# Residual by an identity product, identity products in the waits and a norm in runs, in the second attention of a fused Perceiver layer

### What is the reference?

```python
x = x + cross_attention(context, context, layernorm(x))      # 16 heads of 8
x = x + latent_attention(layernorm(x))
x = x + experts(layernorm(x))                                # top 2 of 8, width 352

def latent_attention(x):                                     # 8 heads; with 32 rows each row sees all 32 keys
    c_kv, c_q = x @ W_dkv, x @ W_dq                          # 32 and 64 wide
    query_c, key_c, value = (c_q @ W_uq), (c_kv @ W_uk), (c_kv @ W_uv)
    query_r, key_r = pope(c_q @ W_qr, angles), pope(x @ W_kr, angles)
    scores = (query_c . key_c + query_r . key_r) * (64 + 32) ** -0.5
    return (softmax(scores) @ value) @ W_out

def pope(x, angles):
    mu1, mu2 = split(softplus(x), 2)
    return concatenate([mu1 * cos - mu2 * sin, mu1 * sin + mu2 * cos])
```

### Which lines change?

The residual of the second attention is made on TensorE, as one more product (identity times the X tile) added into the output's PSUM, and ScalarE copies the sum to X; VectorE is left with the statistics. The rotation of pair 1 moves from GpSimd to VectorE, softplus(2) behind the scores of pair 0. TensorE gets more identity products: 14 behind project_out, 8 and 4 where 6 and 5 were, and 14, 14 and 18 ahead of the outputs of pairs 4, 5 and 6. The sums of the norm of tiles 0 to 11 are made a pair earlier, and its rows in runs of four tiles around the last pair's steps in place of one run of twelve.

```diff
--- before.py
+++ after.py
@@ -367,7 +367,7 @@
                 g.tensor_tensor(TT[:, n % 2, :, 1, 0:16], MC[:, :, 0, :], MS[:, :, 1, :], ALU.subtract).then_inc(b["rot"], 1)
                 g.tensor_tensor(TT[:, n % 2, :, 1, 16:32], MS[:, :, 0, :], MC[:, :, 1, :], ALU.add).then_inc(b["rot"], 1)
             for n in range(PAIRS):
-                if n >= 1:
+                if n >= 2:
                     rotated(n)
                 blocks(n)
             def gather(t):
@@ -501,6 +501,9 @@
                     a.wait_ge(b["pt"], n)
                 a.activation(SE[:, :, :, :].rearrange("p s r m -> p (s r m)"), SD[:, :, :].rearrange("p m k -> p (m k)"),
                              ACT.Exp, scale=(DH + DR) ** -0.5).then_inc(b["se"], 1)
+            def summed(n):
+                a.wait_ge(b["o"], n + 1)
+                a.activation(X[:, 2 * n:2 * n + 2, :], summed_rows, ACT.Copy).then_inc(b["x2"], 1)
             def copied(n):
                 a.wait_ge(c["turned"], n + 1)
                 a.activation(xeT[:, 512 * n:512 * n + 512], bank[(n + 1) % 4][:, :], ACT.Copy).then_inc(c["xeT"], 1)
@@ -529,9 +532,13 @@
                 if n == PAIRS - 1:
                     root_inverse(a, AT_3, 3, 0, LATE)
                 if n == PAIRS:
-                    for m in range(3):
-                        copied(m)
+                    copied(0)
+                if 0 <= n - 1:
+                    summed(n - 1)
+                if n == PAIRS:
+                    copied(1)
             root_inverse(a, AT_3B, 4, LATE, T)
+            copied(2)
             copied(3)
             a.wait_ge(in_moe, 16 * 3)
             a.wait_ge(c["totals"], 1)
@@ -686,16 +693,18 @@
                     v.wait_ge(b["ms"], n)
                 v.scalar_tensor_tensor(out=SPL[:, :, :, :].rearrange("p g a d -> p g (a d)"), in0=LG[:, :, :], scalar=LINEAR,
                                        in1=qkv[:, :, 1, :], op0=ALU.min, op1=ALU.max).then_inc(b["sp"], 1)
-            def rotate_first():
-                v.wait_ge(b["sp"], 1)
+            def rotate_first(n):
+                v.wait_ge(b["sp"], n + 1)
                 halves = SPL[:, :, :, :].rearrange("p g a d -> p (g a) d")
                 full = [128, 36, 16]
+                if n >= 1:
+                    v.wait_ge(b["rot"], 2 * n)
                 v.tensor_tensor(MC[:, :, :, :].rearrange("p g a d -> p (g a) d"), halves, bc(cosT[:, :].unsqueeze(1), full), ALU.mult).then_inc(b["mc"], 1)
                 v.tensor_tensor(MS[:, :, :, :].rearrange("p g a d -> p (g a) d"), halves, bc(sinT[:, :].unsqueeze(1), full), ALU.mult).then_inc(b["ms"], 1)
-                v.wait_ge(b["mc"], 1)
-                v.wait_ge(b["ms"], 1)
-                v.tensor_tensor(TT[:, 0, :, 1, 0:16], MC[:, :, 0, :], MS[:, :, 1, :], ALU.subtract).then_inc(b["rot"], 1)
-                v.tensor_tensor(TT[:, 0, :, 1, 16:32], MS[:, :, 0, :], MC[:, :, 1, :], ALU.add).then_inc(b["rot"], 1)
+                v.wait_ge(b["mc"], n + 1)
+                v.wait_ge(b["ms"], n + 1)
+                v.tensor_tensor(TT[:, n, :, 1, 0:16], MC[:, :, 0, :], MS[:, :, 1, :], ALU.subtract).then_inc(b["rot"], 1)
+                v.tensor_tensor(TT[:, n, :, 1, 16:32], MS[:, :, 0, :], MC[:, :, 1, :], ALU.add).then_inc(b["rot"], 1)
             def normalise(n):
                 v.wait_ge(b["pv"], n + 1)
                 v.reciprocal(inv[:, :, :, :], weighted[:, :, :, 128:132]).then_inc(b["inv"], 1)
@@ -726,42 +735,45 @@
                 if n >= 1:
                     v.wait_ge(b["pv"], n)
                 v.transpose(PTb[:, :, :, :].rearrange("p s r q -> p (s r q)"), SE[:, :, :, :].rearrange("p s r m -> p (s r m)")).then_inc(b["pt"], 1)
-            def residual2(n):
-                v.wait_ge(b["o"], n + 1)
-                own = X[:, 2 * n:2 * n + 2, :]
-                v.tensor_tensor(own, summed_rows, own, ALU.add).then_inc(b["x2"], 1)
+            def summed_stats(n):
                 v.wait_ge(b["x2"], n + 1)
                 for s in range(2):
                     v.bn_stats(ST[:, 2 * n + s, :], X[:, 2 * n + s, :]).then_inc(x2_stats, 1)
             def normalise_x2(first, last):
                 for t in range(first, last):
                     v.tensor_scalar(xe[:, t, :], X[:, t, :], mean[:, t:t + 1], rstd[:, t:t + 1], ALU.subtract, ALU.mult).then_inc(c["xe"], 1)
-            for n in range(-2, PAIRS + 1):
+            for n in range(-2, PAIRS):
                 if 0 <= n - 1:
                     normalise(n - 1)
-                if n + 2 < PAIRS:
+                if n + 2 < PAIRS and n != 0:
                     softplus(n + 2)
-                if n == -2:
-                    rotate_first()
-                if n == PAIRS - 1:
+                if n < 0:
+                    rotate_first(n + 2)
+                if n == 1:
+                    shifts(2, EARLY, T)
+                if 0 <= n:
+                    turn_scores(n)
+                    centred_scores(n)
+                if n == 0:
+                    softplus(2)
+                if 0 <= n - 1:
+                    turn_sums(n - 1)
+                if 0 <= n:
+                    turn_probs(n)
+                if 0 <= n - 1:
+                    summed_stats(n - 1)
+                if n == PAIRS - 2:
                     v.wait_ge(x2_stats, LATE)
                     norm_sums(v, AT_3, 0, LATE)
-                if n == 1:
-                    shifts(2, EARLY, T)
-                if 0 <= n < PAIRS:
-                    turn_scores(n)
-                    centred_scores(n)
-                if 0 <= n - 1:
-                    turn_sums(n - 1)
-                if 0 <= n < PAIRS:
-                    turn_probs(n)
-                if 0 <= n - 1:
-                    residual2(n - 1)
-                if n == PAIRS - 1:
-                    v.wait_ge(rstd_ready, 4)
-                    normalise_x2(0, LATE)
+            v.wait_ge(rstd_ready, 4)
+            normalise_x2(0, 4)
+            normalise(PAIRS - 1)
+            turn_sums(PAIRS - 1)
+            normalise_x2(4, 8)
+            summed_stats(PAIRS - 1)
             v.wait_ge(x2_stats, T)
             norm_sums(v, AT_3B, LATE, T)
+            normalise_x2(8, LATE)
             v.wait_ge(rstd_ready, 5)
             normalise_x2(LATE, T)
             n = [0]
@@ -1071,16 +1083,17 @@
                 t.wait_ge(b["s"], min(n + 2, PAIRS))
                 for s in range(2):
                     for r in range(2):
-                        ins = t.matmul(bank[4 + s][:, 256:384], OS[:, s, r, :], Wvo[:, r, :], start=(r == 0), stop=(r == 1))
+                        t.matmul(bank[4 + s][:, 256:384], OS[:, s, r, :], Wvo[:, r, :], start=(r == 0), stop=False)
+                    ins = t.matmul(bank[4 + s][:, 256:384], I128[:, :], X[:, 2 * n + s, :], start=False, stop=True)
                 ins.then_inc(b["o"], 1)
             t.wait_ge(b["zeroed"], 3)
             turn_normed(0)
             weigh(B - 1, 3)
             turn_inverses(B - 1, 3)
-            for n in range(-3, PAIRS + 1):
+            for n in range(-3, PAIRS):
                 if n == -1:
                     t.wait_ge(x1_ready, T)
-                if 0 <= n < PAIRS:
+                if 0 <= n:
                     latent_scores(n)
                 if n == PAIRS - 1:
                     keep_busy(6, 0)
@@ -1088,25 +1101,30 @@
                     turn_queries(n + 1, 0)
                     turn_keys(n + 1)
                     turn_queries(n + 1, 1)
-                if 0 <= n + 3 < PAIRS:
+                if n + 3 < PAIRS:
                     queries_and_keys(n + 3)
+                if 0 < n + 4 < PAIRS:
+                    turn_normed(n + 4)
                 if n == -3:
                     project_out(T - 1)
-                if 0 < n + 4 < PAIRS:
-                    turn_normed(n + 4)
+                    keep_busy(14, 4)
                 if n == -2:
-                    keep_busy(6, 4)
+                    keep_busy(8, 4)
                 if n == -1:
-                    keep_busy(5, 5)
-                if 0 <= n - 1 < PAIRS - 1:
+                    keep_busy(4, 5)
+                if n + 3 >= PAIRS:
+                    t.wait_ge(b["on"], n)
+                    t.wait_ge(b["keys"], min(n + 2, PAIRS))
+                    keep_busy(18 if n == PAIRS - 1 else 14, 6)
+                if 0 <= n - 1:
                     latent_out(n - 1)
-                if 0 <= n < PAIRS:
+                if 0 <= n:
                     weigh_compressed(n)
-                if n == PAIRS:
-                    for m in range(3):
-                        turn_rows_of(m)
-                    keep_busy(3, 0)
-                    latent_out(n - 1)
+            turn_rows_of(0)
+            keep_busy(3, 0)
+            latent_out(PAIRS - 1)
+            turn_rows_of(1)
+            turn_rows_of(2)
             def route(n):
                 t.wait_ge(c["xeT"], n + 1)
                 for m in range(4 * n, 4 * n + 4):
```

### What did one profiled run look like?

The page is one execution under the profiler, slowest core; times in us unless marked ns, Lnnn a source line. Parts: engine busy times, 40 slices in busy tenths (PEclk is TensorE's granted clock), DMA queues, the critical chain, the costliest instruction groups (busy, mean ns, idle before and its releaser), DMA issues. The chain is left out here.

```text
span 446.3 us, 13896 instructions
## 1 busy us (share of the span) xinstructions
PE 396.1 (89%) x4062; PEld 315.7 (71%) x4062; DVE 316.9 (71%) x935; ACT 313.1 (70%) x892; POOL 236.9 (53%) x449
## 2 busy tenths in 40 slices
PE   2989999999999999999995888986987999999930
PEld 2466777777777777777764666665777999999930
DVE  5567887888878878788784358978767455555636
ACT  4468888898888889888886487743114777777524
POOL 0735656556566566565632277781002777776530
PEclk9999999999999999999999699989959999999995
DMA  6224333331233111111000000000100221111026
GB/s 177 66 81 146 102 88 90 98 88 51 84 88 101 35 36 47 35 47 36 24 3 0 1 1 0 3 1 1 70 26 12 55 56 54 54 49 49 32 73 239
DMA packets 21201, 25.67 MB, mean 58 GB/s; under 512 B 4464, under 2 KB 17712, under 8 KB 21040
## 3 DMA queue, kind: packets, MB, share of 16 engines
q1 hardware_dynamic: 18688, 21.04, 16.1%
q0 software_dynamic: 2048, 4.20, 3.1%
q10 hardware_dynamic: 432, 0.02, 0.1%
HBM read 21.05 MB, written 4.19 MB: 57 GB/s over the span
## 5 line engine op out<-in xcount | busy, mean ns | idle before, releaser
L430 ACT ACTIVATE PR<-PS,nmax 128x257 f32<-128x257 f32 x256 | 118.2, 475 | 25.4 <-DVE nmax L618 25.3
L618 DVE TENSOR_REDUCE nmax<-PS 128x1 f32<-128x257 f32 x256 | 91.0, 418 | 36.6 <-PE PS L940 36.6
L947 PE MATMUL PS<-I,PR 128*128 128x128 f32 x512 | 66.4, 273 | 0.0
L1151 PE MATMUL PS<-XGT,GU 128*128 (+1 forms) x468 | 58.8, 275 | 0.0
L947 PEld LDWEIGHTS PS<-I,PR 128*128 128x128 f32 x512 | 58.0, 141 | 0.3 <-issue 0.3
L378 POOL DMA_INDIRECT XG<-x_table,IDX x32 | 30.8, 963 | 47.8 <-DVE IDX L839 38.3
L306 POOL TENSOR_TENSOR O<-OM 128x64 f32<-128x64 f32 x64 | 20.5, 321 | 66.9 <-DVE OM L638 66.9
L1151 PEld LDWEIGHTS PS<-XGT,GU 128*128 128x128 f32 x468 | 55.4, 192 | 0.2 <-issue 0.2
L430 ACT ACTIVATION_READ_ACCUMULATOR PR<-PS,nmax 128x1 f32 x256 | 52.0, 203 | 0.0
L940 PE MATMUL PS<-KV,QM 32*128 32x257 f32 x512 | 45.8, 427 | 1.9 <-ACT PR L430 1.2
L301 POOL TENSOR_TENSOR CR<-CR,CL 128x256 f32<-128x256 f32 x64 | 39.3, 616 | 10.2 <-DMA CR<-ctxT 10.2
(11 more groups left out here) (192 smaller groups left out, 759.3 us busy)
## 6 DMA issues: line engine op xcount, KB each, us to landing
CR<-ctxT SPq DMA_DIRECT2D x64, 128.0 KB, 2.1
WE<-w_experts SPq DMA_DIRECT2D x8, 576.0 KB, 3.8
Y<-y_table SPq DMA_DIRECT2D x4, 512.0 KB, 5.1
NAMES<-lanes SPq DMA_DIRECT2D x1, 1288.0 KB, 6.2
X<-x SPq DMA_DIRECT2D x4, 256.0 KB, 4.5
x_table<-xe SPq DMA_DIRECT2D x4, 256.0 KB, 2.4
out<-X SPq DMA_DIRECT2D x4, 256.0 KB, 2.3
XG<-x_table,IDX POOLq DMA_INDIRECT x32, 2.6
```

The source lines that it names most:

```text
L430: a.activation(PR[:, j % 2, gr, 0:S], src, ACT.Exp, bias=bias, accum_out=rsum[:, j % 2, gr:gr + 1]).then_inc(exped, 1)
L618: v.tensor_reduce(nmax[:, gr:gr + 1], bank[gr][:, 0:S], AX.X, ALU.max, negate=True).then_inc(max_ready, 1)
L947: ins = t.transpose(bank[4 + ch][:, 128 * gr:128 * gr + 128], PR[:, j % 2, gr, KC * ch:KC * ch + KC], I128[:, :])
L1151: ins = t.matmul(bank[bk][:, 128 * n:128 * n + 128], GU[:, s % WRING, half + 128 * n:half + 128 * n + 128], XGT[:, bass.ds(tile_of(s, own) ...
```

### What were the times without the change?

| | |
|---|---|
| time, median of 3 | 449.22 us (443.7 to 449.9) |
| the profiled execution | 448.15 us, span 446.3 us |
| second attention, from the last step of the first to the first step of the routing | about 243 to 323.5 us of the span |
| PE busy / DVE busy / ACT busy / POOL busy, whole span | 89% / 71% / 70% / 53% |
| granted TensorE clock, mean of the span | 0.959 |
| granted clock in 244 to 250, 298 to 304, 310 to 316, 323 to 330 us | 0.65, 0.80, 0.72, 0.59 |

### What did the forecast say?

The prediction took a ring of waits through TensorE, not one busy engine, to pace the pair loop. Its terms (start, middle, late pairs, tail) summed to +3.7 us on 448 to 449 us: 451.8 us, between 445 and 457.5.

### What happened to the run time?

Run time went up by 1.5%.

The changed kernel took 454.5 us (median of 4 runs, 453.7 to 454.9). The kernel before took 448.7 us in the same session (4 runs, 443.7 to 449.9) and, in two later ones beside the experiments, 447.9 us (7 runs) and 447.1 us (15 runs, 443.2 to 449.8). Two more runs of the last session fell in a slower state of the chip and are left out. The ratio of the changed kernel to the one before was 1.0153 (95% interval 1.0094 to 1.0211): slower by about 7 us; whether by more than 2% is open. The forecast of 451.8 us had the direction and the range (445 to 457.5).

The account below looks back on a forecast made before the run.

Parts of the forecast that it names:

- the tail: Around the last normalisation: 3.16 us of norm becomes one run of four tiles, but last weights come later; 0.
- the late pairs: Pairs 5, 6 and 7: identity products replace waits; 0, +2.2 and +0.2 us, with the held clock offsetting cost in 5 and 7.
- the start: Before the second projection: identity products fill the gap at full clock, 2.2 us back, part lost at softplus(2); -2.0 us.
- the middle: Four pairs: residual products add 0.45 us each to TensorE, and scores wait for ScalarE's later copy; +3.3 us.
- TensorE's ring of waits: Second attention's pair loop: no engine always busy; TensorE's order repeats each 6.6 us, and delays pass on one for one.
- The strongest counter-case: Norm in runs gives 2 us in the tail, steady clock shortens routing products, ScalarE copies in time; about 445 us.

### Why was the prediction right in direction and short in size?

The prediction was 451.8 us, +3.7 on the span by its sum; the spans differed by 6.5 us, and the times of the runs by about 7 (ratio 1.0153). It was right because the terms that it took for the largest were there, at about their sizes. It was short by 2.8 us, of which 1.75 lies in the tail, which it put at nothing, and 1.1 behind the tail, which it left out. The rest nearly cancels: the late pairs cost 0.5 us more than forecast, the start gave 0.4 more, and the middle cost 0.25 less.

The main cause of the slowdown is work put into TensorE's ring of waits at times when TensorE was itself what the ring waited for, or for longer than TensorE stood idle. Two parts of the change did that. The residual as a product on TensorE and a copy on ScalarE cost 4.35 us in the pair loop, by the trace of the kernel with the residual alone put back to VectorE (scores of pair 1 to those of pair 5 in 28.04 us instead of 31.09, the rest of the loop 23.69 instead of 24.99); that kernel took 451.9 us against 454.5, with intervals that overlap. The identity products ahead of the outputs of pairs 4, 5 and 6 cost 2.3 us (rest of the loop in 22.67 us instead of 24.99 with all three left out; 451.0 us). Against these 6.7 us stand 2.9 us gained at the start, which alone, on the kernel before, gave 445.4 us against 447.1, a difference within the noise.

Point by point:

- Start, forecast -2.0: identity products fill the gap ahead of the second projection and the clock holds, and part is lost again at the later softplus of pair 2. Right: -2.94 us up to the scores of pair 1, and 0.54 us of it lost by the scores of pair 2, which is -2.4. The second projection took 2.29 us instead of 4.39. The loss came one wait further on than forecast too: softplus of pair 2 comes later, so GpSimd's rotation does, and TensorE waited 0.5 us for it. The length of the filling was mis-sized: ten records in 1.28 us, from which the forecast took 3.1 us for 28, give 3.6, and they took 3.29 to 3.36.
- Middle, forecast +3.3, from 0.45 us of product a pair and a wait of TensorE for ScalarE's copy of the sum, which stands behind its latent copy. Right in mechanism: +3.6 us over four pairs, 0.5 of it the rotation just told and 3.05 of the product and the copy. With the copy alone moved to VectorE and the product kept, three pairs took 21.03 us, between 19.69 (neither) and 22.25 (both): 0.45 us a pair for the product and 0.52, 0.53 and 0.17 for the place of the copy. The copy ended at 278.39 and the scores began at 278.53. The scores waited for it in two of the four pairs. VectorE's add of 0.42 us, which was taken away, was off the path as forecast: in the kernel before VectorE idled 0.55 us ahead of it in a steady pair, and with the add put back the three pairs took 19.69 us. VectorE's row before:

```profile
278.65 0.42 DVE L732 TENSOR_TENSOR X<-PS,X 128x256 f32<-128x256 f32 x1 [0.55 <-PE PS L1074]
```

- Late pairs, forecast 0, +2.2 and +0.2: identity products stand in three waits; in the outer two the clock that they hold pays for them, in the middle one they only cost. Measured +0.12, +2.39 and +0.43. In the middle one of the three steps the clock had been full before, so 3.36 us of products in a wait of 1.24 us only cost; with those 14 left out the step took 6.45 us instead of 8.21. With the residual back on VectorE the step took 7.77 us: 1.95 over the 5.82 before is of the identity products (forecast 1.9), and 0.44 of the residual (forecast 0.3, though the same product stood at 0.45 in the middle). That products and clock cancel in the outer two is only half right: without products the first of them took 8.83 us instead of 8.22, as the clock fell, the last 7.39 instead of 8.56, as it did not. That the first came out at nothing is also luck of the trace it was read from: with the start alone changed, the same step ran at the full clock in 6.50 us instead of 8.10, and against that draw the products and the residual cost 1.7 us.
- Tail, forecast 0: what the shorter run of norm gives is lost to later weights and to four tiles of norm behind the last statistics. This is the step that failed: +1.75 us. The forecast weighed VectorE's norm alone and did not look at the routing products, which before ran right behind the last output. In the new order the 24 of them stand behind the turning of tiles 8 to 11, whose norm now comes after the last statistics; VectorE waited 2.46 us for them. With the old order of the tail alone the kernel took 452.6 us, and the stretch 9.78 us instead of 10.70. Of the other 0.83 us, 0.44 is the last output's own products for the residual, and 0.43 is no loss: the last weighting ran at the full clock and ended earlier. Before, VectorE came to the choice (323.54) without waiting (TensorE's rows of the kernel before, then VectorE's):

```profile
318.96 1.16 PE L1074 MATMUL PS<-Wvo,OS 128*128 128x128 f32 x8 [0.64 <-DVE OS L711]
319.96 2.74 PE L1113 MATMUL PS<-wrT,xeT 128*128 128x8 f32 x24
```

```profile
323.54 0.25 DVE L780 TENSOR_REDUCE tm<-PS 128x12 f32<-128x96 f32 x1
```

- Behind the tail, not in the sum: +1.1 us, of which 0.7 lies under the identity products ahead of the products that list the rows of each expert (4.91 us instead of 4.18 for the same 24 records). They ran partly at the lower clock in both kernels, for longer in the changed one (granted clock 0.56 against 0.68). No run controlled this.

The strongest counter-case, 2 us from the norm in runs and ScalarE in time for its copy, did not come: the scores of pairs 3 and 4 waited for the copy, and the tail became longer.

What stays open: the undone parts add up to 7.6 us (4.35, 2.32 and 0.92) in the stretches, but the times of single edits moved by 2.6, 3.5 and 1.9 us, and that of the kernel without the 14 products of the middle step by nothing (455.5 us). In the traces the clock falls in other places from run to run, and a fall costs 1.6 to 2.3 us there. Whether that explains the times of the runs without a trace is not shown.

### What carries over to other kernels?

Before work is moved off an engine, see whether the engine that gets it is the one that the others wait for: here VectorE idled about 0.5 us in every steady pair ahead of an add of 0.42 us, and TensorE and ScalarE had no such room. Identity products that hold the clock pay where they end before the wait does (28 records in a gap of 3.2 us gave 2.1 us back) and cost their excess where they do not (28 records in a wait of 1.24 us cost 1.8). When a run of work is cut and spread, follow what stands behind its last piece in every engine's order, not only on the engine that does it.

### What did the runs show of the hardware?

The fall of TensorE's clock did not follow from the length of the wait alone. After waits of 1.90 and 2.48 us the kernel before ran at about half the clock (granted 0.54 and 0.57). With the start alone changed a wait of 1.91 us ended at the full clock (1.00) and one of 2.47 us at the lower (0.51), with outputs of 1.16 and 2.08 us. Without late products one of 2.19 us ended at the lower (0.58) and one of 2.71 us at the full (1.00). The Trainium skill, in "TensorE: Matmul & The Clock Gate", section "What's actually happening", says that the clock has two levels, set by how busy the engine has been recently; the granted clocks from 0.51 to 1.00 given here agree with two levels and stretches that mix them. So a wait is a risk of lost time, not a fixed price, and a single profile shows one draw.

One subtraction on VectorE took 1.94 to 1.96 us in every trace at the same place (pair 1) where its seven sisters take 0.69. Rows of VectorE, then of GpSimd, in the changed kernel:

```profile
265.87 1.94 DVE L732 TENSOR_TENSOR SD<-ST_,nm 128x512 f32<-128x512 f32 x1
274.26 0.69 DVE L732 TENSOR_TENSOR SD<-ST_,nm 128x512 f32<-128x512 f32 x1
```

```profile
265.86 1.41 POOL L362 TENSOR_TENSOR MS<-SPL,sinT 128x576 f32<-128x576 f32 x1
```

VectorE's began 0.01 us after GpSimd's; 265.86 + 1.41 = 267.27, and it ended 0.54 us behind that, nearly as if it had stood still meanwhile. Where the subtraction began first, GpSimd's multiplication was the long one. Rows of VectorE, then of GpSimd, in the kernel before:

```profile
275.99 0.69 DVE L723 TENSOR_TENSOR SD<-ST_,nm 128x512 f32<-128x512 f32 x1
```

```profile
276.04 1.90 POOL L362 TENSOR_TENSOR MS<-SPL,sinT 128x576 f32<-128x576 f32 x1
```

The Trainium skill, in "SBUF — State Buffer", section "SBUF: two separate sides", says that a VectorE operation with two SBUF inputs and a GpSimd operation that reads SBUF exclude each other for a whole instruction, and that the one that starts first holds the other up; the traces agree, with 1.25 us lost by VectorE in the first case and 0.49 us by GpSimd in the second. No run here moved the two apart on purpose.
